# Attention stage: rotation on VectorE, GpSimd work in pieces of 256 columns, value bias folded into the output bias, stacks read by every fourth partition

### What does this kernel compute?

```python
xn = layernorm(x)                                     # (8, 512, 256)
q, k = rope(xn @ Wq.T + bq), rope(xn @ Wk.T + bk)     # 16 heads of 16; pairs rotated by cos and sin of the position
v = xn @ Wv.T + bv
a = softmax(mask(q @ k.T * 16 ** -0.5))               # causal, 512 x 512 for each head
x = x + concat(a @ v) @ Wo.T + bo
```

### What was edited?

All products with sine and cosine go to DVE as single halves of 512 columns, the sines at the end of slots 1 and 2 and the cosines at the start of slots 2 and 3. GpSimd keeps the third piece and the addition of the output bias, both in operations of 256 columns. The bias of the values is no longer added to them: PE multiplies it by `wo` once, and DVE adds the product to `bo`. The values are projected two tiles at a time and copied by ScalarE. The maxima are turned at step 2 instead of step 1. The pieces are written six times, in the order of the stack, and the stack is read in 4 transfers of 24 partitions, each partition 16 KB in one run, instead of 6 transfers of 16 partitions in runs of 1 KB.

```diff
@@ tensor
-            def project_v(n, c, j):
+            def project_v(n, c, i):
...
-                need(t, s["vb"], n * TILES + j)
+                need(t, s["vb"], n * 2 + i)
...
+                for j in range(2):
+                    for k in range(KT):
+                        m = t.matmul(bank[0][:, j * E:(j + 1) * E], xnT[:, k, (2 * i + j) * P:(2 * i + j + 1) * P],
+                                     wqkv[:, k, 2 * E:3 * E], start=(k == 0), stop=(k == KT - 1))
+                m.then_inc(s["v"], 1)
+
+            def value_bias():
+
                 for k in range(KT):
-                    m = t.matmul(bank[0][:, 0:E], xnT[:, k, j * P:(j + 1) * P], wqkv[:, k, 2 * E:3 * E],
+                    m = t.matmul(bank[7][:, 0:E], bvc[:, k:k + 1].to_broadcast([P, P]), wo[:, k, :],
                                  start=(k == 0), stop=(k == KT - 1))
-                m.then_inc(s["v"], 1)
+                m.then_inc(s["bv"], 1)
...
-                    if 0 <= c + 1 < GROUPS and r == 1:
+                    if 0 <= c + 1 < GROUPS and r == 2:
                         turn_maxima(c + 1, c)
...
-                        if near is not None and r in (2, 3, 4, 6):
-                            project_v(near, c, (2, 3, 4, 6).index(r))
+                        if near is not None and r in (3, 6):
+                            project_v(near, c, (r - 3) // 3)
@@ scalar
+            def project_v(n, i):
+                need(a, s["v"], n * 2 + i + 1)
+                need(a, s["pv"], SL * TILES * (n - 1))
+                a.activation(VV[n % 2][:, 2 * i:2 * i + 2, :, 0:D], bank[0][:, :].rearrange("p (n h d) -> p n h d", h=H, d=D), ACT.Copy)\
+                 .then_inc(s["vb"], 1)
...
+                        if near is not None and r in (4, 7):
+                            project_v(near, (r - 4) // 3)
@@ vector
-            def sines(side):
...
+            def sines(n, side, o):
+                u = 2 * n + side
+                need(v, s["qkb"], 4 * n + 2 * side + 2)
+                need(v, s["p2"], 4 * (u - 1))
+                v.tensor_tensor(turned[side][:, o:o + 1, :], raw[:, 1 - o:2 - o, :], sine, ALU.mult).then_inc(s["by_sin"], 1)
+
+            def cosines(n, side, o):
+                u = 2 * n + side
+                need(v, s["by_sin"], 2 * u + 2)
+                v.tensor_tensor(raw[:, o:o + 1, :], raw[:, o:o + 1, :], cosine, ALU.mult).then_inc(s["by_cos"], 1)
...
-                        if far is not None and r in (0, 1, 2, 6):
-                            normal(far, (0, 1, 2, 6).index(r))
-                        if near is not None and r in (3, 4, 5, 7):
-                            project_v(near, (3, 4, 5, 7).index(r))
+                        if far is not None and r in (1, 2, 3, 4):
+                            normal(far, r - 1)
...
+                    if g in (1, 2) and far is not None:
+                        if r in (9, 10):
+                            sines(far, g - 1, r - 9)
                     if g in (2, 3) and far is not None:
-                        if far == 0 and r == 1:
-                            sines(g - 2)
+                        if r in (0, 1):
+                            cosines(far, g - 2, r)
@@ gpsimd
+                need(g, s["bo"], 1)
                 need(g, s["xn"], (n + 1) * TILES)
-                x = X[:, n * TILES:(n + 1) * TILES, :]
-                g.tensor_tensor(x, x, bo[:, :].unsqueeze(1).to_broadcast([P, TILES, E]), ALU.add).then_inc(s["xbo"], 1)
...
+                for j in range(TILES):
+                    x = X[:, n * TILES + j, :]
+                    g.tensor_tensor(x, x, bo[:, :], ALU.add).then_inc(s["xbo"], 1)
...
-                g.tensor_tensor(raw[:, :, :], raw[:, :, :], cosine.to_broadcast([P, 2, T]), ALU.mult).then_inc(s["by_cos"], 1)
...
+                    for hf in range(2):
+                        cols = slice(hf * T // 2, (hf + 1) * T // 2)
+                        g.tensor_tensor(piece[side][:, 2, o, cols], turned[side][:, o, cols], piece[side][:, 1, o, cols], ALU.subtract)\
+                         .then_inc(s["p2"], 1)
@@ sync
-                for c in range(3):
-                    sp.dma_start(BN[n % 2, side, c, :, 0:T].rearrange("(o p) t -> p o t", o=2), piece[side][:, c, :, :])\
+                for i, c in enumerate(PIECE_OF[side]):
+                    sp.dma_start(BN[n % 2, side, i * D * H:(i + 1) * D * H, :].rearrange("(o p) t -> p o t", o=2), piece[side][:, c, :, :])\
                       .then_inc(written[side], 16)
...
-                for i, c in enumerate(PIECE_OF[side]):
-                    sp.dma_start(dst[i * D:(i + 1) * D, :, :], BN[n % 2, side, c, :, 0:T].rearrange("(r h) t -> r h t", h=H)).then_inc(stacked[side], 16)
+                rows = BN[n % 2, side].rearrange("(r h) t -> r (h t)", h=H)
+                for i in range(4):
+                    sp.dma_start(dst[i:STACK:4, :, :].rearrange("p h t -> p (h t)"), rows[i:STACK:4, :]).then_inc(stacked[side], 16)
```

More of the change, by code:

```diff
@@ L95, in build @@
         bqk = sb("bqk", [P, 4])
-        bv = sb("bv", [P, E])
+        bvc = sb("bvc", [P, KT])
         bo = sb("bo", [P, E])
@@ L171, in build @@
         st = [sem(f"st{i}") for i in range(4)]
-        at = sems("at", "xn xt xnT qk qkb by_cos by_sin rope p0 rest1 p1 p2 v vb s mx rest m3 m3T m3s "
-                  "st pexp pv ot bt recip norm onT oT wo xbo x")
+        at = sems("at", "xn xt xnT qk qkb by_cos by_sin rope p0 rest1 p1 p2 v vb s mx m3 m3T m3s "
+                  "bv bo st pexp pv ot bt norm onT oT wo xbo x")
         maxrow, written, stacked = ([sem(f"at_{n}{i}") for i in range(2)] for n in ("maxrow", "written", "stacked"))
@@ L1062, in normal @@
                     need(t, s["xn"], (n + 1) * TILES)
-                    need(t, s["vb"], n * TILES)
+                    need(t, s["vb"], n * 2)
                     maxima_left(c)
@@ L1093, in score @@
                     for side in range(2):
-                        t.wait_ge(stacked[side], 96 * (b + 1))
+                        t.wait_ge(stacked[side], 64 * (b + 1))
                 need(t, s["mx"], m * NS + r - 2)
@@ L1106, in turn_maxima @@
                 b, g = divmod(c, SL)
-                need(t, s["m3"], m + 1)
+                need(t, s["m3"], 4 * (m + 1))
                 if g == 0:
@@ L1110, in turn_maxima @@
                 if g == 1:
-                    need(t, s["vb"], clamp(b + 2, B) * TILES)
+                    need(t, s["vb"], clamp(b + 2, B) * 2)
                     need(t, s["xnT"], clamp(b + 3, B) * KT)
@@ L1141, in values @@
                     need(t, s["ot"], c)
-                    need(t, s["vb"], (b + 1) * TILES)
+                    need(t, s["vb"], (b + 1) * 2)
                     if c == 0:
@@ L1152, in turn_back @@
                 need(t, s["ot"], c + 1)
-                need(t, s["norm"], c)
+                need(t, s["norm"], 2 * c)
                 if c % SL == 0:
                     need(t, s["oT"], c // SL * KT)
+                if c == 0:
+                    need(t, s["bo"], 1)
                 for n in range(TILES):
@@ L1160, in turn_out @@
             def turn_out(b, k):
-                need(t, s["norm"], (b + 1) * SL)
+                need(t, s["norm"], 2 * (b + 1) * SL)
                 need(t, s["oT"], b * KT + k)
@@ L1209, in attn_tensor @@
             for c in range(FIRST, GROUPS + SL):
+                if c == FIRST + 1:
+                    value_bias()
                 slot(c)
@@ L1216, in normal @@
                 need(a, s["qk"], n * 4)
-                need(a, s["v"], n * TILES)
+                need(a, s["v"], n * 2)
                 need(a, s["xt"], n * KT + k + 1)
@@ L1233, in first_piece @@
                 if n and o == 0:
-                    a.wait_ge(written[side], 48 * n)
+                    a.wait_ge(written[side], 96 * n)
                 a.activation(piece[side][:, 0, o, :], turned[side][:, o, :], ACT.Copy).then_inc(s["p0"], 1)
@@ L1272, in slot @@
                         exponentials(c, r)
-                    if r == 1 and 0 <= c + 1 < GROUPS:
+                    if r == 2 and 0 <= c + 1 < GROUPS:
                         maxima(c + 1)
@@ L1320, in normal @@
                                 ALU.subtract, ALU.mult).then_inc(s["xn"], 1)
-            def sines(side):
[L1324 to L1327, removed]
+            def sines(n, side, o):
[7 more added lines that the diff above has]
+                v.tensor_tensor(raw[:, o:o + 1, :], raw[:, o:o + 1, :], cosine, ALU.mult).then_inc(s["by_cos"], 1)
             def rope(n, side, o):
                 u = 2 * n + side
-                need(v, s["by_sin"], u + 1)
-                need(v, s["by_cos"], u + 1)
+                need(v, s["by_cos"], 2 * u + o + 1)
                 half = turned[side][:, o, :]
@@ L1339, in rest @@
                 v.tensor_tensor(half, half, piece[side][:, 0, o, :], ALU.subtract).then_inc(s["rest1"], 1)
[L1341 to L1345, removed]
             def maximum(m, r):
@@ L1357, in split_maxima @@
```

(66 more changed lines are left out.)

### Where does the old version spend its time?

One profiled execution on the slowest core, in us unless ns is written; L12 is line 12 of the kernel. 1 busy time (PEld: TensorE's weight loads), 2 busy tenths in 40 slices (PEclk: granted clock), 3 DMA queues, 4 the chain that ended last, 5 costly groups with the idle time before them and its releaser, 6 DMA issues.

```text
span 2470.2 us, 40450 instructions
## 1 busy us (share of the span) xinstructions
PE 2086.4 (84%) x9848; PEld 1301.8 (53%) x9849; DVE 1317.2 (53%) x3908; ACT 850.5 (34%) x1994; POOL 827.0 (33%) x783
## 2 busy tenths in 40 slices
PE   6999999998955898888889899999999996754465
PEld 4556777775522444444444555677777654433342
DVE  5543333334744666767664544333333476779775
ACT  1113333333732454545445111333333471123211
POOL 4775333334023212222200577533333202222220
PEclk9999999999975888989899899999999998876688
DMA  9423333332525555443450622333333450000001
GB/s 315 166 109 122 103 105 105 104 104 96 180 71 81 61 78 78 69 61 47 62 74 2 234 105 107 122 105 105 105 102 104 136 183 1 0 0 0 0 0 68
DMA packets 133601, 226.73 MB, mean 92 GB/s; under 512 B 21398, under 2 KB 100758, under 8 KB 132630
## 3 DMA queue, kind: packets, MB, share of 16 engines
q1 hardware_dynamic: 104854, 147.25, 25.7%
q0 software_dynamic: 27648, 77.89, 8.4%
q10 hardware_dynamic: 992, 0.27, 0.1%
HBM read 128.08 MB, written 96.86 MB: 91 GB/s over the span
## 4 chain that ended last, share of the span: by engine, by line
PE 68%; DVE 16%; issue 7%; POOL 2%; DMA 2%; ACT 2%; DVEq 1%; SPq 0%; ACTq 0%; POOLq 0%
PE bank L721 14%; PE bank L738 10%; PE bank L405 10%; PE bank L420 5%; PE bank L704 3%; PE bank L1146 3%; PE bank L1099 3%; PE bank L1131 3%; PE bank L1549 3%; PE bank L731 3%; PE bank L1075 2%; POOL slots_in L986 2%; PE bank L1084 2%; PE bank L1174 2%; DVE work L1358 1%
## 5 line engine op out<-in xcount | busy, mean ns | idle before, releaser
L836 POOL DMA_INDIRECT choices_out<-work x288 | 275.9, 958 | 464.7 <-DVE work L791 455.2
L721 PE MATMUL bank<-w,work 128*128 x1152 | 391.8, 463 | 0.0
L1351 DVE TENSOR_REDUCE work<-bank 128x1 f32<-128x384 f32 (+3 forms) x352 | 220.7, 639 | 195.4 <-PE bank L1102 194.6
L738 PE MATMUL bank<-w,work 88*128 x1152 | 296.0, 379 | 0.0
L1263 ACT ACTIVATE work<-bank 128x512 f32<-128x512 f32 (+1 forms) x352 | 191.6, 556 | 211.3 <-PE bank L1134 208.2
L721 PEld LDWEIGHTS bank<-w,work 128*128 128x128 f32 x1152 | 196.0, 190 | 64.8
L405 PE MATMUL bank<-work,w 128*128 128x512 f32 x440 | 208.3, 626 | 1.5 <-ACT work L470 0.8
L738 PEld LDWEIGHTS bank<-w,work 88*128 88x128 f32 x1152 | 195.7, 190 | 15.8
L420 PE MATMUL bank<-ws,work 128*128 128x256 f32 (+1 forms) x768 | 194.0, 398 | 6.4 <-DVE work L668 6.4
L787 DVE TENSOR_TENSOR work<-work,bank 128x176 f32<-128x176 f32 x288 | 97.3, 338 | 186.6 <-ACT work L764 184.6
L755 ACT ACTIVATE work<-bank 128x256 f32<-128x256 f32 x288 | 110.3, 383 | 241.5 <-PE bank L704 222.7
(11 more groups left out here) (217 smaller groups left out, 3421.2 us busy)
## 6 DMA issues: line engine op xcount, KB each, us to landing
work<-slots_in SPq DMA_DIRECT2D x288, 136.0 KB, 2.1
work<-choices_out SPq DMA_DIRECT2D x64, 512.0 KB, 4.2
w<-pieces SPq DMA_DIRECT2D x96, 256.0 KB, 9.2
pieces<-work SPq DMA_DIRECT2D x48, 256.0 KB, 5.8
w<-in_w SPq DMA_DIRECT2D x2, 5632.0 KB
w<-in_w SPq DMA_DIRECT2D x2, 2816.0 KB
choices_out<-work POOLq DMA_INDIRECT x288
X<-in_L_attn_x SPq DMA_DIRECT2D x8, 512.0 KB, 9.2
```

The lines of the kernel that those rows point to most:

```text
L721: m = t.matmul(bank[2 + r % 2][:, 0:2 * I], xT[:, r % 2, k * P:(k + 1) * P], w13[:, k, bass.ds(expert[r] * (2 * I), 2 * I)], start=(k == 0 ...
L738: m = t.matmul(bank[6 + h][:, 0:E], hT[:, h, c * P:(c + 1) * P], w2[0:HK, c, bass.ds(expert[r - 2] * E, E)], start=(c == 0), stop=(c == 1))
L836: g.indirect_dma_start(YT[:, :], bass.IndirectOffsetOnAxis(yidx[:, (r - 2) % UNROLL:(r - 2) % UNROLL + 1], 0), ys[:, q, :], None).then_inc ...
L1351: v.tensor_reduce(nmx[:, n, hs[0]:hs[0] + len(hs)], max_bank(m, r)[:, 0:len(hs) * w].rearrange("p (h k) -> p h k", k=w), AX_X, ALU.max, ne ...
```

### What were the times without the change?

| what | value |
|---|---|
| time, median of 3 | 2460.36 us |
| the profiled execution's own time | 2472.14 us |
| span in the profile | 2470.2 us |
| busy over the span: PE, DVE, ACT, POOL | 84%, 53%, 34%, 33% |
| attention, first stretch 740 to 760 us: PE busy, DMA share, granted PE clock | 12.12 us, 0.90, 0.50 |
| attention, stretch 1160 to 1200 us: PE, DVE, ACT, POOL busy | 36.39, 22.68, 17.92, 4.48 us |
| DVE maxima (L1351), whole kernel | 352 operations, 639 ns each |
| ACT exponentials (L1263), whole kernel | 352 operations, 556 ns each |
| four steps of the split maxima on DVE (L1358 to L1364), 700 to 1200 us | 1191, 663, 617 and 175 ns each |
| cosines and third piece on POOL (L1445, L1449), 700 to 1200 us | 2374 and 2131 ns each |
| value bias on DVE (L1344), 700 to 1200 us | 415 ns each |

### What was expected?

The prediction took TensorE as the attention stage's limit, idle at two recurring waits. Gains of 65 + 16 - 12 + 12 + 10, about 91 us, gave 2369 us, range 2335 to 2412.

### Did it help?

New time over old: 0.9598, so faster.

| | median us | runs |
|---|---|---|
| before | 2459.61 | 2454.53 to 2472.6 (4) |
| after | 2363.06 | 2359.8 to 2364.83 (4) |

The ratio is 0.9598, with a 95% interval of 0.956 to 0.9637: 96.5 us faster. The two profiled executions differ by more, 2470.2 to 2360.1 us of span, because that of before lies at the long end of its range; what follows splits these 110 us.

The account below looks back on a forecast made before the run.

Parts of the forecast that it names:

- turn of the maxima: TensorE's 2.4 us wait for DVE's split before turning the maxima nearly vanishes in 32 slots: 65 us counted of 77.
- value projections: Attention stage: two double-width projections emptied by ScalarE save about two waits of 1 us in each of 8 batches: 16 us.
- new waits for maxima banks: DVE's added work sits in slots already holding rope and rest, so new waits for free banks are charged: 12 us lost.
- clock: Attention stage: fewer gaps in TensorE's work should keep the clock up (0.98 in one stretch, 0.81 in the next): 12 us.
- start of the stage: Exposed wait for the pieces: longer reads over more partitions halve the last two, six writes give part back: 10 us gained.
- The split of the maxima held up by GpSimd: DVE's tiny split steps wait while GpSimd operations of 2.1 to 2.4 us run; split falls from about 2.6 to 1 us.
- The strongest way to the other side: Doubled writes delay the keys' read past next scores: 15 us waiting in each of 7 batches, near 2475 us; slower 0.05.
- 30 us more work for DVE: Per batch DVE gains eight operations of 0.69 us and loses four of 0.42 us: 30 us in all, mostly fitting idle time.

### Why was the prediction right?

The forecast of 2369 us (2335 to 2412) met 2363 us. Direction and mechanism were right; the sizes of the terms were not, and their errors cancelled. That the total came within 6 us is luck.

**The main cause, as measured.** TensorE no longer stands still at two places that recur in the attention, at the turn of the maxima (47.9 us before, 6.4 after) and between value projections (15.8 before, 1.9 after), and so keeps its clock. After the first scores its idle time fell from 79.9 to 25.5 us, and the same 3464 matmuls took 461 instead of 507 us with the granted clock at 0.97 instead of 0.88; a batch fell from about 74 to 59 us. The new transfers keep a third wait from arising once the batches are that short. No single part of the change does this. Put back alone, the old transfers cost 52 us, the rotation on GpSimd 35 us, the values in four parts emptied by DVE 31 us; the turn one step earlier costs nothing. These add up to more than the 96.5 us of the whole, since each was undone with the other parts in place.

| term of the forecast, us | counted | between the two traces |
|---|---|---|
| turn of the maxima | 65 | 41.5 |
| value projections | 16 | 13.9 |
| new waits for maxima banks | -12 | -1.1 |
| clock | 12 | 46.1 |
| start of the stage | 10 | 9.3 |
| sum | 91 | 109.7 |

The two profiled executions differ by 110.1 us, the medians by 96.5. Smaller waits, some gone and some new, about cancel.

**The split of the maxima held up by GpSimd** was counted at 65 us, together with the later turn. The reading was right: a cast of 16 columns took 1191 ns, and ended within 0.03 us of the end of the GpSimd operation beside it; with the rotation on DVE and the rest in short pieces it took 355 ns, and the wait went from 47.9 to 6.4 us. The Trainium skill, in "SBUF — State Buffer", section "Who interferes with whom", says that DVE and GpSimd share a pair of ports as an exclusive lock, held for a whole instruction; the trace agrees, in those common ends. The size was too high because the mean wait of 2.4 us was taken for all 32 slots, 77 us; the trace of before has it in only 20 of them, and 47.9 us is the whole stage's. With the rotation back on GpSimd the kernel took 2398.2 us, 35 us more. Length alone explains about 10 us: with the work that stays on GpSimd in operations of 1024 columns it took 2373.1 us.

**The values** were counted at 16 us, and cost 31 when put back in four parts emptied by DVE. TensorE's 21 waits between projections were then longer than before the change (up to 1.7 us instead of 1.0), and the clock fell at the end of some of them: the same four matmuls took 2.05 us instead of 1.10.

**The transfers** were counted at 10 us, for the start of the stage alone, and the start did become 9.3 us shorter. Of these 7.2 us lie behind the first write's issue, from where the first scores took 30.2 us instead of 37.4; put back alone, the old transfers made the start 7.1 us longer. The other 2 us lie ahead of it and are not the transfers': before, DVE idled 3.0 us ahead of its first statistics, where its code waited for the table of sines and cosines, and the change moves that wait behind them. What the reasoning left out is what the old transfers would do once a batch lasts 59 us: it took the trace of before as it was, where TensorE waited 4.5 us in all for a transfer after the first scores. In the fast kernel they become the limit: the rows of the turned maxima queue behind 1.5 MB of keys, one of them landing 10.4 us after its issue, and TensorE waits 33.2 us for such rows in ten waits. In the kernel before, where batches last about 74 us, the same new transfers gave only 15.8 us.

**The strongest way to the other side**, doubled writes that push the keys' read past the next scores, did not happen: after the first scores TensorE waits for no piece. With the new layout a transfer into the stack from first issue to landing takes 9.6 us at the start of the stage, instead of 15.6, and the writes fit in.

**The charge of 12 us for new waits** on the maxima's banks was too high; they are 5.1 us, 4.0 before. It rested on 30 us more work for DVE, but DVE's busy time over the stage fell from 398.7 to 378.1 us, as the four steps of the split went from 2.6 to 1.0 us. **The clock** was counted at 12 us as a term of its own and is the term that was mis-sized most: busy time fell by 46 us. That is not a further gain beside the undoings above, since the clock falls again behind the waits that they bring back.

### What carries over to other kernels?

When a wait is removed, every transfer that had room in the old period has to be costed against the new one; the trace of the slow kernel cannot show a wait that only the fast kernel has. Small transfers that the next step needs, such as rows of maxima, should not be queued behind megabytes. A mean wait is to be multiplied by the number of waits that the trace has, not by the number of slots. A DVE operation of 16 columns that takes a microsecond is to be laid beside GpSimd's timeline: if the two end together, shorten or move GpSimd's work.

### What did the runs show of the hardware?

With the old transfers put back, six transfers of 256 KB into 16 neighbouring partitions each, in runs of 1 KB, moved 116 to 125 GB/s with the DMA share at 1.14 to 1.16. The four transfers of 24 partitions at every fourth, in runs of 16 KB, took 9.6 us instead of 15.6 for the same 1.57 MB. Spread and run length were changed together, so these runs do not tell which counts. The Trainium skill, in "SBUF — State Buffer", section "Door 1: The DMA port swizzle", puts 16 neighbouring partitions on 4 of 16 ports and gives 104 GB/s for them; the old layout's 116 to 125 GB/s lies 12 to 20% above that.

The clock's share was larger than expected: 20 waits of 2.4 us on average (up to 4.3) at the turn and 22 of up to 1.0 us between projections went with a mean granted clock of 0.88, against 1.00 in most of the steady part after, and value projections of four matmuls took 2.05 or 1.10 us by it.
